# Heads of a graph attention layer: ScalarE's exp of a slot ahead of its two hi copies

### Which function is being tuned?

```python
def gat_layer(x, graph, W, b):
    h = x @ W
    s = jnp.einsum('bnd,bmd->bnm', h, h) * graph
    s = jnp.where(s == 0.0, NEG_INF, s)
    a = jax.nn.softmax(s, axis=2)
    return jnp.einsum('bnm,bmd->bnd', a, h) + b
heads = jax.vmap(lambda W, b: gat_layer(flow_x, graph, W, b))(Wh, bh)
...
cat = jnp.moveaxis(heads, 0, 2).reshape(B, N, H * D)
x = jax.nn.leaky_relu(cat, negative_slope=0.01)
out = gat_layer(x, graph, W_out, b_out)
```

### What was edited?

In each slot of the heads stage ScalarE now issues the exp of the slot's score tile first (with the copy that precedes it in every eighth slot) and the two hi copies behind it. The order of VectorE and TensorE, the buffers and the semaphores stay as they are.

```diff
@@ -963,11 +963,6 @@
                     act.wait_ge(att_done, c + 1)
                     wait(act, z_filled, c)
                     act.activation(att_below[:, :], att[64:128, :], ACT.Copy).then_inc(moved, 1)
-                for n in (2 * s - 10, 2 * s - 9):
-                    if 0 <= n < BLOCKS:
-                        act.wait_ge(turned, n + 1)
-                        wait(act, av_done, n - 3)
-                        act.activation(PTh[n % 4][:, :], t_bank(t_item(n // 8, n % 8))[:, :], ACT.Copy).then_inc(pt_hi, 1)
                 if s < SLOTS:
                     u, i = s // NT, s % NT
                     if i == 5 and u < HEADS - 1:
@@ -978,6 +973,11 @@
                         wait(act, turned, 8 * (c - 1))
                     act.activation(P[c % 2][:, i % 4, :], neg[i % 2][:, :], ACT.Exp, bias=nmax[:, i % 2, :], scale=-1.0,
                                    accum_out=den[c % 2][:, i % 4:i % 4 + 1]).then_inc(exp_done, 1)
+                for n in (2 * s - 10, 2 * s - 9):
+                    if 0 <= n < BLOCKS:
+                        act.wait_ge(turned, n + 1)
+                        wait(act, av_done, n - 3)
+                        act.activation(PTh[n % 4][:, :], t_bank(t_item(n // 8, n % 8))[:, :], ACT.Copy).then_inc(pt_hi, 1)
                 if s in (SLOTS, SLOTS + 3):
```

### What did one profiled run look like?

The page is one execution under the profiler, slowest core; times in us unless marked ns, Lnnn a source line. Parts: engine busy times, 40 slices in busy tenths (PEclk is TensorE's granted clock), DMA queues, the critical chain, the costliest instruction groups (busy, mean ns, idle before and its releaser), DMA issues. The chain is left out here.

```text
span 469.5 us, 6424 instructions; the slowest of 8 cores (462.3 to 469.5 us)
## 1 busy us (share of the span) xinstructions
PE 413.4 (88%) x2214; PEld 318.8 (68%) x2216; DVE 365.0 (78%) x587; ACT 326.7 (70%) x514; POOL 209.4 (45%) x176
## 2 busy tenths in 40 slices
PE   6677899989989999999999999999999876794993
PEld 5435667767866787878787878878756665542772
DVE  6766978999758989999898989899756877826312
ACT  4477898999547888788787878788846841782321
POOL 4558889997016044434444434444407004442001
PEclk9767999999969999999999999999999995997898
DMA  5996200000000110110110011011000000000001
GB/s 102 286 195 132 59 2 0 1 0 1 2 0 0 24 23 24 23 24 23 24 23 10 14 25 22 24 23 25 1 1 1 1 0 2 0 1 1 0 0 24
DMA packets 13955, 13.43 MB, mean 29 GB/s; under 512 B 8482, under 2 KB 9698, under 8 KB 13922
## 3 DMA queue, kind: packets, MB, share of 16 engines
q1 hardware_dynamic: 11618, 6.72, 7.0%
q0 software_dynamic: 2304, 6.29, 5.9%
HBM read 14.82 MB, written 0.29 MB: 32 GB/s over the span
## 5 line engine op out<-in xcount | busy, mean ns | idle before, releaser
L1075 DVE TENSOR_TENSOR heads_PTl<-heads_T_ps,heads_PTh 128x512 fp32r<-128x512 f32 x128 | 83.8, 688 | 10.1 <-ACT heads_PTh L970 10.1
L1070 DVE CUSTOM_DVE_ANT_0 heads_neg<-layer_S_ps,program_mask 128x1024 f32<-128x1024 f32 x64 | 77.8, 1220 | 10.0 <-PE layer_S_ps L872 9.3
L970 ACT ACTIVATE heads_PTh<-heads_T_ps 128x512 fp32r<-128x512 f32 x128 | 69.2, 590 | 22.1 <-PE heads_T_ps L884 21.9
L979 ACT ACTIVATE heads_P<-heads_neg,heads_nmax 128x1024 f32<-128x1024 f32 x64 | 74.1, 1157 | 12.8 <-DVE heads_nmax L1070 10.4
L269 POOL TENSOR_TENSOR first_y<-first_y,first_e 128x1024 f32<-128x1024 f32 x31 | 73.6, 2397 | 6.4 <-ACT first_e L531 5.9
L872 PE MATMUL layer_S_ps<-heads_x_cols,heads_y_st 128*128 128x512 f32 x256 | 70.7, 399 | 3.3 <-DVE heads_y_st L1033 2.6
L884 PE MATMUL heads_T_ps<-program_ident,heads_P 128*128 128x128 f32 x512 | 68.4, 274 | 2.0 <-DVE heads_PTl L1075 1.9
L884 PEld LDWEIGHTS heads_T_ps<-program_ident,heads_P 128*128 128x128 f32 x512 | 59.4, 140 | 12.9 <-DVE heads_PTl L1075 4.9
L872 PEld LDWEIGHTS layer_S_ps<-heads_x_cols,heads_y_st 128*128 128x128 f32 x256 | 47.1, 188 | 18.5 <-DVE heads_y_st L1033 5.6
L895 PE MATMUL heads_O_ps<-heads_PTh,heads_x_rows 128*128 128x512 f32 x128 | 56.6, 442 | 0.0
L895 PE MATMUL heads_O_ps<-heads_PTl,heads_x_rows 128*128 128x512 f32 x128 | 50.6, 395 | 0.0
(11 more groups left out here) (382 smaller groups left out, 779.2 us busy)
## 6 DMA issues: line engine op xcount, KB each, us to landing
program_adjT<-in_adjT_dram POOLq DMA_DIRECT2D x8, 512.0 KB, 10.1
heads_rB<-row_dram SPq DMA_DIRECT2D x14, 256.0 KB, 3.9
program_mask<-in_adj_dram POOLq DMA_DIRECT2D x8, 256.0 KB, 19.7
program_wT<-in_WhT_dram SPq DMA_DIRECT2D x2, 256.0 KB
program_w_twice<-in_L_gnn_Wh_dram SPq DMA_DIRECT2D x2, 256.0 KB
program_x<-in_x_dram SPq DMA_DIRECT2D x1, 256.0 KB, 3.8
first_y<-in_HT_dram SPq DMA_DIRECT2D x1, 256.0 KB, 5.9
first_raw_h<-in_H_dram SPq DMA_DIRECT2D x1, 256.0 KB, 6.2
```

Source lines behind the costliest of these rows:

```text
L970: act.activation(PTh[n % 4][:, :], t_bank(t_item(n // 8, n % 8))[:, :], ACT.Copy).then_inc(pt_hi, 1)
L979: act.activation(P[c % 2][:, i % 4, :], neg[i % 2][:, :], ACT.Exp, bias=nmax[:, i % 2, :], scale=-1.0, accum_out=den[c % 2][:, i % 4:i % 4 ...
L1070: dve.tensor_tensor_reduce(neg[i % 2][:, :], S_ps[r % 2][:, :], k.mask[:, i, :], -1.0, 3.0e38, ALU.add, ALU.min, nmax[:, i % 2, :]).then_i ...
L1075: dve.tensor_tensor(PTl[n % 4][:, :], t_bank(t_item(n // 8, n % 8))[:, :], PTh[n % 4][:, :].bitcast(F32), ALU.subtract).then_inc(pt_lo, 1)
```

### How fast was the old version?

| | |
|---|---|
| time, median of 3 runs | 471.86 us (471.12 to 472.55) |
| profiled execution | 471.23 us |
| its span (slowest core, core 6) | 469.5 us |
| TensorE busy | 413.4 us, 88% |
| VectorE busy | 365.0 us, 78% |
| ScalarE busy | 326.7 us, 70% |
| GpSimd busy | 209.4 us, 45% |

### What was predicted before the run?

VectorE was taken as the fullest engine the change touches in the heads stage. A slot takes 3.21 - 0.31 + 1.82 = 4.72 us; 59 slots gain 1.51 us each, 89 us, raised to 92: 564 us, range 549 to 578.

### What happened to the run time?

New time over old: 1.204, so slower.

The changed kernel takes 568.02 us (567.57 to 568.32), against 471.49 us of the kernel before in the same session: a ratio of 1.204, 95% interval 1.202 to 1.207, or 96.5 us more. The profiled execution has a span of 565.7 us on its slowest core, 96.2 us more than before.

The account below looks back on a forecast made before the run.

Parts of the forecast that it names:

- The ring exists and no buffer opens it: Heads stage, slots 5 to 63: score pass, exp, first hi, two lo passes, next score pass become one closed chain.
- What VectorE waits out: Each heads-stage slot: exp start to hi 1.15 us, hi to lo 0.63 us, hand-over some 0.04 us; 1.82 us.
- The waiting that goes: Heads stage: VectorE's old waits ahead of score pass and lo, 10.0 and 10.1 us, drop out, 0.31 us a slot.
- the edges: Start and end of the heads stage: the 0.31 us holds some waiting there, so 89 us was raised to 92 us.
- The length of the slot: Heads stage: a slot grows from 3.21 to 4.72 us, 1.51 us more in each of 59 slots.
- TensorE is nearly full but has slack: Heads stage: TensorE is nearly full too, but works a slot ahead through its buffers; no size given.
- The way to the other side: Heads stage: hi always later, exp delaying the next score pass equally before; time stays 471 us; within 0.3%: 0.01.
- The reading set against it: Heads stage, old order: the profile rows show hi starting before the score pass ends; no size given.

### Why was the prediction right?

The main cause is a closed ring that runs once per slot through VectorE and ScalarE: score pass, exp, hi, two lo passes, next score pass. VectorE issues the lo passes of a slot ahead of the next score pass, lo waits for hi, and hi was put behind the exp of the same slot, which waits for the score pass. VectorE's waiting for hi grew from 10.1 to 113.3 us, and the kernel's time by 96.5 us, from 471.5 to 568.0 us. With the wait of lo for hi taken out and ScalarE's new order kept, the kernel took 489.0 us, and the same edit in the old order 494.2 us: where lo does not wait for hi, the new order costs nothing. With the exp cut to half of its columns the changed kernel fell by 30.3 us, VectorE's wait by 30.4 us, and the old order did not move (ratio 1.000). With only the second of a slot's two hi copies put behind the exp the kernel took 521.9 us, and VectorE's waits for hi fell by 48.2 us, close to the 46.2 us of the time.

- *The ring exists and no buffer opens it*: right. A plain slot is 1.26 + 1.15 + 0.61 + 1.20 = 4.22 us with no gap between its links. In the Trainium skill the page "PSUM — Partial Sum Buffer", section "Engine vs sequencer instructions", says that the queues of ScalarE and VectorE are strict first in, first out. The traces agree: VectorE stood still for 1.79 us in a slot with the next score pass behind the waiting lo, although that pass had its score tile, filled by 307.49 us where the pass started at 310.49 us.
- *What VectorE waits out, 1.15 + 0.63 + 0.04 = 1.82 us in each of 59 slots*: right. In the changed kernel VectorE waited 1.79 or 1.80 us for hi in 58 of them, and 2.82 us in the first. From the start of the exp to hi it was 1.15 us, from hi to lo 0.61 us.
- *The waiting that goes, 0.31 us a slot, 18 us*: sized too high. Ahead of the score pass 8.8 us went, and of the 10.1 us ahead of lo 5.1 us lay in these 59 slots, together 13.9 us or 0.24 us a slot. The other 5.0 us lay behind the last exp, where the change takes no wait away. The prediction had allowed 3 us for the edges.
- *The length of the slot, 4.72 us; 92 us in all; 564 us*: near. A late slot takes 4.76 us, which is 3.21 - 0.24 + 1.79, and the time came out 4 us above. Not counted in the sum was the tail: from the last exp to the next stage it grew from 22.8 to 26.3 us.
- *TensorE is nearly full but has slack*: right in what counts. In the changed kernel it came to wait 66.5 us for lo, which looks like a cause. With the wait of lo for hi taken out, the banks that TensorE waits for still came back behind the exp, and its wait was 12.8 us.
- *The way to the other side, that the exp delayed the score pass just as much in the old order*: it fell with the time of the changed kernel, and with the half exp, which is worth nothing in the old order. The reading set against it was too broad: hi does not always start before the score pass of its slot ends. In the slot of the hi at 250.85 us the score pass ran from 249.59 us for 1.23 us, so hi started 0.03 us behind its end; six times, eight slots apart, lo waited 0.65 us for such a late hi. In the slot of the hi at 257.71 us the reading holds, as the score pass ran from 257.64 us.

### What carries over to other kernels?

When two engines with fixed issue order pass work to each other in both directions, write the chain around one turn: if an instruction waits for a result that itself hangs on an instruction of the same turn on the first engine, the turn takes the sum of the links, however free each engine looks. The order in which one engine issues two independent results can close such a ring with no instruction added. Its mark here was idle time of the same length, 1.79 us, in every turn on the engine at one end of the ring, put down to the engine at the other. A cheap test is to shorten one link: if the time falls by the whole of it in every turn, the link lies in the chain that sets the turn. Here 0.52 us less in each of 56 slots is 29 us, and the time fell by 30.3 us.

### What did the runs show that was not expected?

With lo taken ahead of hi, subtracting a constant tile, the exp in front is the better order, by 5.3 us (488.98 against 494.24): which order is good hangs on which of the two split passes comes first. Behind lo, hi waits 56.2 us in the old order and 17.0 us in the new one, where ScalarE waits 38.2 us for the score pass instead, so its waits sum to nearly the same. What differs is VectorE: in the old order it waits 10.5 us for ScalarE's copy for the next head, in the new one not at all, and some 5 us of that come back as longer waits for TensorE.

The gaps in TensorE's work cost little clock. In the heads stage its granted clock was 1.00 of full speed before, the upper of its two levels (2.4 GHz), and 0.97 and 0.99 in the two halves of the stage after, though its busy share there fell from about 98% (34.37 us in the 35 us from 180 to 215 us) to 74% (112.25 us in the 151 us from 149 to 300 us). The means below 1.00 hold short falls to the lower level, 0.50 (1.2 GHz). In one of them the clock was 0.50 from 235 to 237 us, after TensorE had stood idle from 231 to 233 us; from 234 us on TensorE was busy throughout, and from 238 us the clock was 1.00 again.

The Trainium skill's page "Perfetto Trace Analysis", section "Optimization Strategy", reads a gap that repeats on the engine that should be full as a possible sign that SBUF or PSUM is too small for the next tile. Here such a gap, VectorE's 1.79 us in slot after slot, came from issue order: with the same number of buffers it went away once lo did not wait for hi (4.7 us of waiting ahead of lo in all, where it was 113.3 us).
